# Softmax denominators: one of the seven additions per batch moved from VectorE to GpSimd

## The edit

VectorE adds tiles 0 to 3 as before. GpSimd waits for tile 5's exponentials and writes tile 4 plus tile 5 into `numer_pair`, which is channel half 1 of `x_t`. VectorE then adds that pair in a single addition where it had added tile 4 and tile 5 in turn, and goes on with tiles 6 and 7. GpSimd's wait stands behind its bias addition for the same batch.

```diff
         numer_sum = x_t[:, 0, :]
+        numer_pair = x_t[:, 1, :]
...
-        SUMS = TILES - 1
+        SUMMED_BY_DVE = (1, 2, 3, 5, 6, 7)
+        SUMS = len(SUMMED_BY_DVE)
...
+            def sum_pair(n):
+
+                pool.wait_ge(exp_done, n * 2 * TILES + 12)
+                nc.gpsimd.tensor_tensor(numer_pair, numer_slots[0], numer_slots[1], ALU.add).then_inc(pair_summed, 1)
+
             bias_x(0)
+            sum_pair(0)
...
                 if b < B - 1:
                     bias_x(b + 1)
+                    sum_pair(b + 1)
...
                 for m in tiles:
-                    dve.wait_ge(exp_done, n * 2 * TILES + 2 * m + 2)
+                    if m == 5:
+                        dve.wait_ge(pair_summed, n + 1)
+                    else:
+                        dve.wait_ge(exp_done, n * 2 * TILES + 2 * m + 2)
                     if m > 1:
-                        dve.wait_ge(summed, n * SUMS + m - 1)
-                    nc.vector.tensor_tensor(numer_sum, numer_slots[m % 4], numer_slots[0] if m == 1 else numer_sum,
-                                            ALU.add).then_inc(summed, 1)
+                        dve.wait_ge(summed, n * SUMS + SUMMED_BY_DVE.index(m))
+                    nc.vector.tensor_tensor(numer_sum, numer_pair if m == 5 else numer_slots[m % 4],
+                                            numer_slots[0] if m == 1 else numer_sum, ALU.add).then_inc(summed, 1)
...
-                    sum_numerators(n, range(1, 6))
+                    sum_numerators(n, (1, 2, 3, 5))
                     residues_weights([5])
                     sum_numerators(n, [6])
                     small_weights()
                     sum_numerators(n, [7])
...
                     if one:
-                        sum_numerators(n, [4, 5])
+                        sum_numerators(n, [5])
                     transposed_dots(b, 1)
                     if one:
                         sum_numerators(n, [6, 7])
```

More of the change, by code:

```diff
@@ L215, in hybrid_kernel @@
         (xt_ready, xt_act, xt_dve, proj_ready, stack_hi, stack_copied, stack_lo, bias_rows_loaded, w2_turned, b1_turned, gt_ready, g_ready, scores_ready, max_done,
-         max_split, max_t_ready, max_rows, st_ready, exp_done, summed, av_ready, ao_ready, x_biased, wout_ready, x1_done) = map(sem, [
+         max_split, max_t_ready, max_rows, st_ready, exp_done, pair_summed, summed, av_ready, ao_ready, x_biased, wout_ready, x1_done) = map(sem, [
             "xt_ready", "xt_act", "xt_dve", "proj_ready", "stack_hi", "stack_copied", "stack_lo", "bias_rows_loaded", "w2_turned", "b1_turned", "gt_ready", "g_ready",
-            "scores_ready", "max_done", "max_split", "max_t_ready", "max_rows", "st_ready", "exp_done", "summed",
+            "scores_ready", "max_done", "max_split", "max_t_ready", "max_rows", "st_ready", "exp_done", "pair_summed", "summed",
             "av_ready", "ao_ready", "x_biased", "wout_ready", "x1_done"])
```

## The program it belongs to

```python
xf = x.reshape(b, n, c)                      # b=4, n=1024, c=256
theta, phi, g = xf @ W_theta + b_theta, xf @ W_phi + b_phi, xf @ W_g + b_g   # 32 channels each
scores = einsum('bnf,bmf->bnm', theta, phi)
attn = softmax(scores, axis=-1)
out = einsum('bnm,bmf->bnf', attn, g) @ W_out + b_out
return x + out.reshape(b, h, w, c)
```

## Baseline

| | before |
|---|---|
| median of 3 runs | 606.29 us |
| the profiled execution | 606.0 us |
| its span in the profile | 604.2 us |
| TensorE busy | 571.7 us (95%) |
| VectorE busy | 424.8 us (70%) |
| ScalarE busy | 283.5 us (47%) |
| GpSimd busy | 116.7 us (19%) |
| numerator additions (L821), all four batches | 28, a median near 1.22 us each |
| share of TensorE in the chain that ended last | 78% |
| share of VectorE in it | 12% |

### Its profile

One profiled execution on the slowest core, in us unless ns is written; L12 is line 12 of the kernel. 1 busy time (PEld: TensorE's weight loads), 2 busy tenths in 40 slices (PEclk: granted clock), 3 DMA queues, 4 the chain that ended last, 5 costly groups with the idle time before them and its releaser, 6 DMA issues.

```text
span 604.2 us, 10069 instructions
## 1 busy us (share of the span) xinstructions
PE 571.7 (95%) x3608; PEld 446.1 (74%) x3608; DVE 424.8 (70%) x1072; ACT 283.5 (47%) x519; POOL 116.7 (19%) x106
## 2 busy tenths in 40 slices
PE   5999999999999999899999989999999999999994
PEld 4847874968738688477786864447999999999993
DVE  3786766898668986789513753598569779779747
ACT  3165565355653565632654234434444444444441
POOL 3300500006000060000501000005541541541500
PEclk9998999999999999999999999998999999999998
DMA  5602200151000120000882138940202023023001
GB/s 182 235 1 84 75 1 2 50 212 35 0 0 0 63 94 0 1 1 33 219 238 100 44 139 303 415 187 2 71 2 104 21 85 104 24 81 104 30 6 69
DMA packets 18458, 51.60 MB, mean 85 GB/s; under 512 B 2765, under 2 KB 5488, under 8 KB 15353
## 3 DMA queue, kind: packets, MB, share of 16 engines
q1 hardware_dynamic: 17320, 50.94, 24.3%
q10 hardware_dynamic: 1104, 0.23, 0.2%
HBM read 37.53 MB, written 12.58 MB: 83 GB/s over the span
## 4 chain that ended last, share of the span: by engine, by line
PE 78%; DVE 12%; ACT 5%; issue 3%; DMA 1%; DVEq 0%; ACTq 0%; SPq 0%; POOL 0%
PE ps L1238 30%; PE ps L1585 15%; PE ps L1543 5%; PE ps L1495 5%; PE ps L1345 2%; PE ps L1553 2%; PE ps L1266 2%; PE ps L1470 2%; PE ps L1279 2%; PE ps L1288 2%; DVE q_t L765 2%; DVE neg_halves L783 2%; PE ps L1307 2%; DVE x_t L821 1%; DVE xn_lo L709 1%
## 5 line engine op out<-in xcount | busy, mean ns | idle before, releaser
L637 ACT ACTIVATE h_hi<-ps,b_now 128x512 fp32r<-128x512 f32 x64 | 44.1, 688 | 81.9 <-PE ps L1238 81.9
L1132 DVE TENSOR_TENSOR h_lo<-h_f,h_hi 128x512 fp32r<-128x512 f32 x64 | 47.4, 740 | 44.9 <-ACT h_f L640 44.9
L1585 PE MATMUL ps<-w_hi,h_hi 128*128 128x256 f32 x256 | 72.3, 282 | 0.6 <-issue 0.6
L1585 PE MATMUL ps<-w_hi,h_lo 128*128 128x256 f32 x256 | 72.4, 283 | 0.0
L1585 PE MATMUL ps<-w_lo,h_hi 128*128 128x256 f32 x256 | 72.4, 283 | 0.0
L460 POOL TENSOR_TENSOR xb<-xc,b_now 128x256 f32<-128x256 f32 x32 | 37.1, 1190 | 141.7 <-DVE xc L991 141.7
L783 DVE TENSOR_REDUCE neg_halves<-ps 128x1 f32<-128x512 f32 x64 | 40.0, 684 | 21.3 <-PE ps L1266 21.1
L1238 PE MATMUL ps<-xc_hi,w_hi 128*128 128x512 f32 x128 | 51.5, 403 | 0.4 <-DVE idle L980 0.4
L1585 PEld LDWEIGHTS ps<-w_hi,h_hi 128*128 128x128 f32 x256 | 48.9, 191 | 3.8 <-issue 1.0
L1238 PE MATMUL ps<-xc_lo,w_hi 128*128 128x512 f32 x128 | 51.1, 399 | 0.0
L1585 PEld LDWEIGHTS ps<-w_lo,h_hi 128*128 128x128 f32 x256 | 48.9, 191 | 2.4
(11 more groups left out here) (225 smaller groups left out, 1299.2 us busy)
## 6 DMA issues: line engine op xcount, KB each, us to landing
tv_slots<-in_L_ffn_tv_W_dram SPq DMA_DIRECT2D x13, 1024.0 KB, 7.9
xin<-in_x_dram SPq DMA_DIRECT2D x4, 1024.0 KB, 4.9
t<-in_x_dram SPq DMA_DIRECT2D x4, 1024.0 KB, 6.0
normal_t<-xn_hi SPq DMA_DIRECT2D x8, 512.0 KB, 4.0
normal_t<-xn_lo SPq DMA_DIRECT2D x8, 512.0 KB, 4.3
xc_hi<-normal_t SPq DMA_DIRECT2D x8, 512.0 KB, 4.9
xc_lo<-normal_t SPq DMA_DIRECT2D x8, 512.0 KB, 5.6
out_dram<-res SPq DMA_DIRECT2D x7, 512.0 KB, 3.5
```

Of the source, the lines that this page charges most:

```text
L637: nc.scalar.activation(h_hi[:, j, :], ps[:, j % 2, :], ACT.Relu, bias=b1_now[:, half, j:j + 1])
L1132: nc.vector.tensor_tensor(h_lo[:, j, :], h_f32[:, j % 2, :], h_hi[:, j, :].bitcast(F32), ALU.subtract).then_inc(h_split, 1)
L1585: last = mm(ps[:, 4 + 2 * half + i // 2, (i % 2) * C:(i % 2 + 1) * C], hs[:, j, tok], ws[:, j, :], start=(j == 0 and k == 0 and i % 2 == 0 ...
```

## A guess before measuring

Batch 0 was taken as bound by VectorE's additions, later batches by TensorE's own stream. Terms of 2.1 us (batch 0) and 0.5 us (later batches) made 2.6 us, forecasting 608.9 us, between 607.3 and 611.2 with 8 chances in 10.

## Measured

New time over old: 1.0128, so slower.

The changed kernel took 613.0 us (median of 4 runs, 612.48 to 615.37) beside 606.15 us for the kernel before (median of 4, 605.18 to 606.37). The ratio is 1.0128, with a 95% interval of 1.0116 to 1.0141: 1.28% slower, 6.9 us by the medians and 7.8 us by the ratio. The profiled execution is the longest of the four, 615.37 us with a span of 613.6, so it shows more than the typical loss: its mean granted TensorE clock is 0.978, that of the other three 0.984 or 0.985.

The account below looks back on a forecast made before the run.

Parts of the forecast that it names:

- The direction: Whole kernel: slower by over 0.2% at chance 0.82, within 0.2% at 0.14, faster by over 0.2% at 0.04.
- Batch 0's wait: Batch 0's softmax: GpSimd's pair ends near 41.65 us, VectorE's addition near 42.95, so the denominators start 2.1 us later.
- The later batches: Batches 1 to 3: last sum ends at 183.1 us, TensorE wants it at 182.92; 0.1 to 0.3 us each, 0.5 for three.
- Little contention: During GpSimd's addition of tiles 4 and 5: VectorE mostly waits, so little contention was expected; no size given.

## Review

### Why the prediction was wrong

I forecast 608.9 us, between 607.3 and 611.2; the kernel took 613.0 us. The direction and the main wait were right, and the sum was too small.

**The main cause of the outcome.** GpSimd's addition of tiles 4 and 5 takes 2.37 us, cannot start before tile 5's exponentials end, and stands in front of VectorE's remaining sums, of which the last releases TensorE. In batch 0 this moved the denominators from 44.51 to 46.73 us, and TensorE's longer idle time (2.84 us in place of 0.65) was followed by a half-clock stretch that cost 3.4 us in place of 1.7. With the change in batch 0 alone the kernel was 0.64% slower (609.6 us beside 605.79), and with it in batches 1 to 3 alone 0.43% (608.15 us beside 605.38), of 1.28% for both.

**Batch 0's wait: right.** The prediction had GpSimd at 2.3 us for the pair, taken from half of the 4.59 us of a 128x2048 addition, and the denominators 2.1 us later. Measured were 2.37 and 2.2 us. The Trainium skill's "GPSIMD Engine Reference", section "3.1 Elementwise — side-by-side cycle accounting", puts a two-input addition at about 2.6 cycles for each element at 1.2 GHz; the estimate from that is 2.2 us for 1,024 elements, a little under the 2.37 us of the trace.

**The step that failed: the wait was taken for the whole loss.** The sum was 2.1 us for batch 0 plus 0.5 us for the later batches, and it had no term for TensorE's clock, although TensorE was to idle for 2.2 us more. The granted clock behind the denominators fell to 0.50 in the kernel before, too, but for half as long. Across the profiles of all eight kernels, batch 0 looks like this:

| TensorE's idle time ahead of batch 0's denominators | what the lower clock cost in batch 0 |
|---|---|
| 2.84 us (changed kernel), 2.86 (change in batch 0 alone), 2.67 (VectorE makes all seven sums, GpSimd's is unused) | 3.4 us each |
| 1.58 us (the same, with half of GpSimd's sum) | 1.7 us |
| 0.65 us (kernel before), and the same batch 0 in two kernels changed only in batches 1 to 3 | 1.7 us, 0 and 0 |
| 1.67 us, then 17 products of unused result (otherwise the changed kernel) | 0 |

So the clock cost 1.7 to 3.4 us more in batch 0 than with 0.65 us of idle time, and the prediction had this term at nothing. With 17 products of unused result put on TensorE inside that wait, and VectorE's and GpSimd's work unchanged, the clock stayed at 1.00, the way from the denominators to the copy of g took 7.59 us in place of 10.84, and the kernel came down to 1.0079 of the time before, from 1.0128. The Trainium skill's "TensorE: Matmul & The Clock Gate", section "What's actually happening", says that TensorE's clock is set by how busy the engine has been recently; the run agrees, with a clock of 1.00 in place of 0.50.

**The later batches: the mechanism was right, the term too small.** The prediction had the last sum end 0.1 to 0.3 us after TensorE wanted it, 0.5 us for three batches. The last sum came where it was put (an estimate of 183.1 us for batch 2; measured 187.50, less the 4.33 us that this batch started late, is 183.17). But in the kernel before TensorE started the denominators at 182.75, not at 182.92, and by the time that it reached the output products the stall had grown to 0.57 us (traced in batch 1; 0.5 us in each of the other two), 1.6 us for three; what the handover from VectorE and the weight loads each add to it was not taken apart. In the profiled execution the clock then fell in batches 2 and 3 as well, 1.7 us each time. With batch 0 undone, and so only these batches changed, the kernel was 0.43% slower (608.15 us beside 605.38). With VectorE's 0.68 us copy moved ahead of the pair on top of that, the profile has neither the stall nor the half clock in these batches, and 0.19% was left (606.01 us beside 605.38).

**The sum as measured.** The spans of the two profiled executions differ by 9.4 us, and the distance can be followed from point to point. It is 3.8 us behind batch 0 (VectorE's reciprocal into sink_source starts at 91.66 us before and 95.43 after), 4.3 us behind batch 1 (its reciprocal into r_comp, 112.69 and 117.02), 6.5 us behind batch 2 (190.67 and 197.17), 8.8 us behind batch 3 (268.65 and 277.40), and 9.4 us once the weights are merged (419.46 and 428.88). So batch 0 cost 3.8 us, its wait of 2.2 us and about 1.5 us of clock. Batches 1 to 3 cost 5.0 us, of which 3.4 are the two half-clock stretches and 1.6 the stalls. The last 0.65 us were lost between 394 and 420 us, where the kernel before had 1.7 us of lower clock and the changed one 3.4; what the clock and what a later start of the stage add to it was not taken apart. This is the longest of the four executions. The other three were 2.2 to 2.9 us shorter, at a mean clock of 0.984 or 0.985 in place of 0.978, so they ran less at half clock; in which stage is not on record. By the medians the whole loss is 6.9 us, and by the ratio 7.8. Half-clock stretches appeared in batch 0, 1, 2 or 3, and in these profiles a stall of 0.3 us in batches 1 to 3 was followed by one in four of nine cases; why in these and not in the others is open.

**"Little contention": right here, and for a reason that matters.** The prediction said that VectorE mostly waits while GpSimd adds. It did wait for the pair, so its sums kept their 1.23 us. But there was nothing to win by overlap either. With VectorE making its own seven sums and GpSimd adding the same tiles for nobody, VectorE's sum of tile 5 took 3.23 us in place of 1.23, the denominators of batch 0 started at 46.75 us, where the changed kernel has 46.73, and the kernel took 610.11 us beside 605.38. With GpSimd's unused addition halved it took 607.08 us beside 605.79. The Trainium skill's "SBUF — State Buffer", section "Who interferes with whom", says that a VectorE instruction with two SBUF inputs contends with a GpSimd instruction that reads SBUF, and that the order of issue decides which of the two is blocked; the runs agree, with VectorE held up in batch 0 (3.23 us) and GpSimd in batch 3 (3.42 us in place of 2.38).

### What to carry to other kernels

Work handed to a slower engine late in a dependent chain lengthens the chain, even where it shortens the busy engine's total; price it from the moment its last input is ready, and ask what else in the busy engine's queue (here a 0.68 us copy) will stand behind the wait. Where the new wait makes TensorE idle, add a term for its clock: here, with the change in batch 0 alone, 2.2 us of waiting cost 3.9. And before a VectorE addition is moved to GpSimd, check where the operands of both engines lie: two additions from SBUF took turns.

### What the runs showed of the hardware

- VectorE's and GpSimd's additions from SBUF excluded each other in both directions: 3.23 us in place of 1.23 for VectorE, 3.42 in place of 2.38 for GpSimd, by which came first. A VectorE copy out of PSUM ran in its usual 0.69 us beside the same GpSimd addition.
- A stall of TensorE of 0.3 us in a stream that was otherwise dense could be followed by a half-clock stretch that cost 1.7 us: in four of nine such stalls (batches 2 and 3 of the changed kernel, and batch 1 of two variants). In the 15 batches 1 to 3 of the five profiles without the stall there was none.
- The lower clock came in portions that cost 1.7 us or twice that, not in proportion to the idle time ahead of it: nothing or 1.7 us behind 0.65 us of idle time, 1.7 us behind 1.58 us, 3.4 us behind 2.67 to 2.86 us, in one profile of each kernel.
